# Turning x and context on VectorE in 32-row blocks instead of on TensorE, in a gated cross-attention and mixture-of-experts kernel

## The diff under test

x and ctx are loaded a second way: the column quarter g (128 columns) goes to partitions 32g to 32g+31, where a partition holds row s of each of the 16 blocks of 32 rows. VectorE's transpose works on square blocks of 32, so one instruction on `cut[:, :, c*32:(c+1)*32]` yields 128 partitions x 512 tokens. Partition 32g+i of chunk c then holds column 128g + 32c + i, and the weights are loaded in the same order of rows. The turned probabilities are all copied by ScalarE (`DVE_TURNS` is empty). The plain x stays resident in three buffers and is used for the residual too, so `x_again` is no longer loaded.

```diff
-DVE_TURNS = (1, 3, 5, 7, 9, 11, 13, 15)
+NB32 = S // HD
+DVE_TURNS = ()
...
-        x_sb = sb("x_sb", [P, 2, NT, D])
-        ctx_sb = sb("ctx_sb", [P, NT, D])
+        x_sb = sb("x_sb", [P, 3, NT, D])
+        x_cut = sb("x_cut", [P, NB32, P])
+        ctx_cut = sb("ctx_cut", [P, NB32, P])
...
-        A_STEPS = [("x", 0), ("x", 1), ("x", 2), ("x", 3), ("c", 0), ("c", 1), ("c", 2), ("q", 0), ("c", 3),
-                   ("g", 0), ("k", 0), ("v", 0)]
-        A_AT = {2: [("x", 0, 0), ("x", 1, 0)], 3: [("x", 2, 0), ("x", 3, 0)], 6: [("c", 0, 0)],
-                7: [("c", 1, 0), ("q", 0, 0), ("c", 2, 0), ("q", 0, 1)], 8: [("c", 3, 0)], 10: [("g", 0, 0)],
-                11: [("k", 0, 0)], 12: [("k", 0, 1)], 15: [("v", 0, 0)]}
+        A_STEPS = [("q", 0), ("g", 0), ("k", 0), ("v", 0)]
+        A_AT = {7: [("q", 0, 0), ("q", 0, 1)], 10: [("g", 0, 0)], 11: [("k", 0, 0)], 12: [("k", 0, 1)],
+                15: [("v", 0, 0)]}
+        X_TURN = {2: (0,), 3: (1,), 4: (2,), 5: (3,)}
+        C_TURN = {6: (0,), 7: (1,), 9: (2,), 10: (3,)}
...
+        x_cut_v = a["x"].rearrange("b (j s) (g m) -> b g s j m", s=HD, m=P)
+        c_cut_v = a["ctx"].rearrange("b (j s) (g m) -> b g s j m", s=HD, m=P)
...
+            def load_cut(to, of, done):
+                for g in range(PARTS):
+                    sp.dma_start(to[g * HD:(g + 1) * HD], of[g]).then_inc(done, 16)
...
-                    if s == T_LOAD and b + 3 < BATCHES:
-                        sp.wait_ge(a_made, count_at(b + 1, "x", ND - 1))
-                        sp.wait_ge(aggr_set, (b + 2) * NT)
-                        sp.dma_start(x_sb[:, (b + 3) % 2], x_v[b + 3]).then_inc(x_in[(b + 3) % 2], 16)
-                    if s == 10 and not (isinstance(b, int) and b + 2 >= BATCHES):
-                        since(sp, a_made, count_at(n, "c", ND - 1), passed)
-                        sp.dma_start(ctx_sb[:], c_v[b + 2]).then_inc(ctx_in, 16)
-                    if it := due(s, b, par, lives, [t - 4 for t in T_Y]):
-                        q, bb, _ = it
-                        since(sp, x2_set, bb * NT + q - 1, passed)
-                        sp.dma_start(x_again[:, q % 2], x_t[bb * NT + q]).then_inc(again_in[q % 2], 16)
+                    if s == 6 and b + 2 < BATCHES:
+                        sp.wait_ge(xT_set, (n + 1) * ND)
+                        load_cut(x_cut, x_cut_v[b + 2], x_cut_in)
+                    if s == T_LOAD and b + 2 < BATCHES and b >= 0:
+                        since(sp, x2_set, b * NT)
+                        sp.dma_start(x_sb[:, (b + 2) % 3], x_v[b + 2]).then_inc(x_in[(b + 2) % 3], 16)
+                    if s == 11 and b + 2 < BATCHES:
+                        sp.wait_ge(cT_set, (n + 1) * ND)
+                        load_cut(ctx_cut, c_cut_v[b + 2], ctx_in)
...
+            def turn_chunk(n, what, c):
+                to, cut, loaded, done = {"x": (xT, x_cut, x_cut_in, xT_set), "c": (cT, ctx_cut, ctx_in, cT_set)}[what]
+                dve.wait_ge(loaded, (n + 1) * 16 * PARTS)
+                if n > 0:
+                    if what == "x":
+                        dve.wait_ge(a_made, count_at(n - 1, "g", 0))
+                    else:
+                        dve.wait_ge(late_made, n)
+                nc.vector.transpose(to[:, c].rearrange("p (j t) -> p j t", t=HD), cut[:, :, c * HD:(c + 1) * HD])\
+                    .then_inc(done, 1)
...
-                        nc.vector.tensor_tensor(x2[:, q % 2], y_ps[:], x_again[:, q % 2], ALU.add).then_inc(x2_set, 1)
+                        nc.vector.tensor_tensor(x2[:, q % 2], y_ps[:], x_sb[:, bb % 3, q], ALU.add).then_inc(x2_set, 1)
+                    if b >= 0 and nxt:
+                        for what, at in (("x", X_TURN), ("c", C_TURN)):
+                            for c in at.get(s, ()):
+                                turn_chunk(b + 1, what, c)
...
-                if what in "cx":
...
-                    for t in range(NT):
-                        last = turn(bank[:, t * P:(t + 1) * P], of[:, t, k * P:(k + 1) * P])
-                elif what == "v":
-                    pe.wait_ge(a_hi, count_at(n, "c", ND - 1))
+                if what == "v":
+                    pe.wait_ge(cT_set, (n + 1) * ND)
```

More of the change, by code:

```diff
@@ L99, in attention_phase @@
         wo = sb("wo", [P, D])
+        wo_cut = sb("wo_cut", [P, ND, P])
         gate_w = sb("gate_w", [P, ND, HD])
@@ L126, in attention_phase @@
         oT = sb("oT", [P, HQ * P])
-        x_again = sb("x_again", [P, 2, D])
         x2 = sb("x2", [P, 2, D])
@@ L176, in attention_phase @@
         padded = sem("padded")
-        x_in = [sem(f"x_in{i}") for i in range(2)]
+        x_in = [sem(f"x_in{i}") for i in range(3)]
+        x_cut_in = sem("x_cut_in")
+        xT_set = sem("xT_set")
+        cT_set = sem("cT_set")
         gate_in = sem("gate_in")
@@ L184, in attention_phase @@
         ctx_in = sem("ctx_in")
-        again_in = [sem(f"again_in{i}") for i in range(2)]
         x2_out = [sem(f"x2_out{i}") for i in range(2)]
@@ L223, in attention_phase @@
         info_step = sem("info_step")
-        A_STEPS = [("x", 0), ("x", 1), ("x", 2), ("x", 3), ("c", 0), ("c", 1), ("c", 2), ("q", 0), ("c", 3),
-                   ("g", 0), ("k", 0), ("v", 0)]
-        A_AT = {2: [("x", 0, 0), ("x", 1, 0)], 3: [("x", 2, 0), ("x", 3, 0)], 6: [("c", 0, 0)],
-                7: [("c", 1, 0), ("q", 0, 0), ("c", 2, 0), ("q", 0, 1)], 8: [("c", 3, 0)], 10: [("g", 0, 0)],
-                11: [("k", 0, 0)], 12: [("k", 0, 1)], 15: [("v", 0, 0)]}
-        A_OUT = [2, 2, 3, 4, 6, 7, 8, 8, 9, 11, 13, 16]
-        FIRST_STEPS = [("c", 0), ("c", 1), ("c", 2), ("c", 3), ("k", 0),
-                       ("x", 0), ("x", 1), ("x", 2), ("x", 3), ("q", 0), ("v", 0), ("g", 0)]
+        A_STEPS = [("q", 0), ("g", 0), ("k", 0), ("v", 0)]
+        A_AT = {7: [("q", 0, 0), ("q", 0, 1)], 10: [("g", 0, 0)], 11: [("k", 0, 0)], 12: [("k", 0, 1)],
+                15: [("v", 0, 0)]}
+        A_OUT = [8, 11, 13, 16]
+        X_TURN = {2: (0,), 3: (1,), 4: (2,), 5: (3,)}
+        C_TURN = {6: (0,), 7: (1,), 9: (2,), 10: (3,)}
+        FIRST_STEPS = [("k", 0), ("v", 0), ("q", 0), ("g", 0)]
         NA = len(A_STEPS)
@@ L252, in attention_phase @@
         NCONST = 16
-        PREPARE_AT = {(-1, 2): "q", (-1, 3): "mask", (0, 1): "gate", (0, 6): "wo"}
+        PREPARE_AT = {(-1, 1): "q", (-1, 2): "mask", (0, 1): "gate", (0, 6): "wo"}
         GD, GP = 11, 5
@@ L279, in attention_phase @@
         T_NORM, T_LOAD = 9, 10
-        RING = [("x", 0, 0), ("x", 1, 1), ("x", 2, 0), ("x", 3, 1), ("late", 0, 1), ("c", 0, 0), ("c", 1, 1),
-                ("q", 0, 0), ("c", 2, 1), ("c", 3, 1), ("g", 0, 0), ("k", 0, 1), ("v", 0, 0)]
+        RING = [("late", 0, 0), ("q", 0, 1), ("g", 0, 0), ("k", 0, 1), ("v", 0, 0)]
         def ring_at(what, k):
@@ L317, in attention_phase @@
         x_v = a["x"].rearrange("b (t p) d -> b p t d", p=P)
-        c_v = a["ctx"].rearrange("b (t p) d -> b p t d", p=P)
-        x_t = a["x"].rearrange("b (t p) d -> (b t) p d", p=P)
+        x_cut_v = a["x"].rearrange("b (j s) (g m) -> b g s j m", s=HD, m=P)
+        c_cut_v = a["ctx"].rearrange("b (j s) (g m) -> b g s j m", s=HD, m=P)
         out_t = a["out"].rearrange("(n p) d -> n p d", p=P)
@@ L371, in _, with load_rows @@
         def _(sp):
-            sp.dma_start(ctx_sb[:], c_v[0]).then_inc(ctx_in, 16)
+            def load_cut(to, of, done):
+                for g in range(PARTS):
+                    sp.dma_start(to[g * HD:(g + 1) * HD], of[g]).then_inc(done, 16)
+            def load_rows(to, of, done):
+                for g in range(PARTS):
+                    sp.dma_start(to[g * HD:(g + 1) * HD],
+                                 of[g * P:(g + 1) * P].rearrange("(c i) m -> i c m", i=HD)).then_inc(done, 16)
+            load_cut(ctx_cut, c_cut_v[0], ctx_in)
+            load_cut(x_cut, x_cut_v[0], x_cut_in)
+            load_rows(mask_bias, a["wq"].rearrange("d h e -> d (h e)"), wq_in)
+            load_rows(wv_raw, a["wv"].rearrange("d h e -> d (h e)"), wv_in)
             sp.dma_start(x_sb[:, 0], x_v[0]).then_inc(x_in[0], 16)
-            sp.dma_start(mask_bias[:], a["wq"].rearrange("(c p) h e -> p c (h e)", p=P)).then_inc(wq_in, 16)
-            sp.dma_start(wv_raw[:], a["wv"].rearrange("(c p) h e -> p c (h e)", p=P)).then_inc(wv_in, 16)
             sp.wait_ge(consts_set, NCONST)
-            sp.dma_start(gate_w[:, :, 0:E], a["gate_w"].rearrange("(c p) e -> p c e", p=P)).then_inc(gate_in, 16)
+            load_rows(gate_w[:, :, 0:E], a["gate_w"], gate_in)
             sp.dma_start(x_sb[:, 1], x_v[1]).then_inc(x_in[1], 16)
@@ L552, in _ @@
         def _(act):
-            act.dma_start(wk_raw[:], a["wk"].rearrange("(c p) h e -> p c (h e)", p=P)).then_inc(wk_in, 16)
+            for g in range(PARTS):
+                act.dma_start(wk_raw[g * HD:(g + 1) * HD],
+                              a["wk"][g * P:(g + 1) * P].rearrange("(c i) h e -> i c (h e)", i=HD)).then_inc(wk_in, 16)
```

(46 more changed lines are left out.)

## The program it belongs to

```python
x = x + tanh(g_xattn[0]) * xattn(layernorm(x), ctx_1024, mask, Wq, Wk, Wv, Wo)
x = x + tanh(g_ffn[0]) * moe(layernorm(x), gate_w, gate_b, w1, b1, w2, b2)

def xattn(q_in, kv_in, mask, Wq, Wk, Wv, Wo):
    q = einsum('bsi,ihd->bshd', q_in, Wq)      # 16 heads, summed in fours to 4
    k = einsum('bsi,ihd->bshd', kv_in, Wk)     # 4 heads
    v = einsum('bsi,ihd->bshd', kv_in, Wv)
    ...
    scores = where(mask, einsum('bhsd,bhad->bhsa', q_g, k), -inf)
    attn = softmax(scores / HD ** 0.5, axis=-1)
    return einsum('bhsa,bhad->bhsd', attn, v) ... @ Wo
```

## The kernel as it stood

| | us |
|---|---|
| time, median of 3 runs (2408.09 to 2412.09) | 2411.86 |
| time of the profiled execution | 2407.23 |
| span of the profiled execution | 2405.5 |
| TensorE busy, share of the span | 2328.5 (97%) |
| VectorE busy | 1513.5 (63%) |
| ScalarE busy | 1300.9 (54%) |
| stretch of 37.15 us (300 to 337.15), one batch of the attention stage: TensorE busy | 37.15 |
| same stretch: VectorE busy | 28.65 |
| same stretch: ScalarE busy | 22.86 |
| same stretch: DMA share | 0.46 |

### Its profile

How to read it: one execution, slowest core, us unless ns; L and a number is a source line. 1 busy time by engine, 2 the same in 40 slices (tenths; PEclk the granted TensorE clock), 3 DMA queues, 4 the chain that set the end, 5 groups by cost and what they waited for, 6 DMA issues and landing times.

```text
span 2405.5 us, 38719 instructions
## 1 busy us (share of the span) xinstructions
PE 2328.5 (97%) x14045; PEld 1944.9 (81%) x14045; DVE 1513.5 (63%) x2576; ACT 1300.9 (54%) x2213; POOL 1242.2 (52%) x1360
## 2 busy tenths in 40 slices
PE   7999999999479999999999999999999999999998
PEld 4666666666269999999999999999998999999997
DVE  3778777777456565656656565665656565656653
ACT  3656566666245555555555555555555555555553
POOL 1345455454655455564654556564545556555541
PEclk9999999999769999999999999999999999999999
DMA  8454444433242424344443534344252525434342
GB/s 221 149 145 134 154 126 153 153 123 106 71 134 92 118 84 124 87 111 111 110 109 97 115 97 110 100 107 122 80 121 86 132 75 130 102 102 106 93 102 40
DMA packets 265036, 272.45 MB, mean 113 GB/s; under 512 B 38640, under 2 KB 171536, under 8 KB 264848
## 3 DMA queue, kind: packets, MB, share of 16 engines
q1 hardware_dynamic: 241600, 227.31, 32.2%
q0 software_dynamic: 22192, 42.15, 9.1%
q10 hardware_dynamic: 1056, 0.52, 0.1%
HBM read 209.97 MB, written 59.98 MB: 112 GB/s over the span
## 4 chain that ended last, share of the span: by engine, by line
PE 71%; DVE 0%; DMA 0%; POOL 0%; issue 0%; ACT 0%; ACTq 0%; DVEq 0%
PE y_ps L67 12%; PE y_ps L68 12%; PE y_ps L69 12%; PE bank_x L961 6%; PE bank_x L960 6%; PE bank_x L959 6%; PE bank_z L961 3%; PE bank_z L960 3%; PE bank_z L959 3%; PE bank_y L961 2%; PE bank_y L960 2%; PE bank_y L959 2%; PE bank_y L1433 1%; DMA y_sb<-xn_table,take 0%; POOL out_rows L1194 0%
## 5 line engine op out<-in xcount | busy, mean ns | idle before, releaser
L67 PE MATMUL y_ps<-w_hi,h_lo 128*128 128x512 f32 x1280 | 509.4, 398 | 1.1 <-DVE h_lo L1354 1.1
L68 PE MATMUL y_ps<-w_lo,h_hi 128*128 128x512 f32 x1280 | 504.0, 394 | 0.0
L69 PE MATMUL y_ps<-w_hi,h_hi 128*128 128x512 f32 x1280 | 498.8, 390 | 0.0
L1165 POOL TENSOR_TENSOR w_raw<-w_raw 128x256 f32<-128x256 f32 x127 | 122.2, 962 | 543.5 <-DMA w_raw<-in_w 543.5
L959 PE MATMUL bank_x<-x_hi,w_lo 128*128 128x320 f32 x1024 | 316.1, 309 | 4.1 <-DVE x_lo L1348 2.9
L1354 DVE SCALAR_TENSOR_TENSOR h_lo<-c_sb,h_hi 128x640 fp32r<-128x640 f32 x256 | 249.5, 975 | 110.4 <-ACT h_hi L1262 110.3
L961 PE MATMUL bank_x<-x_hi,w_hi 128*128 128x320 f32 x1024 | 318.0, 311 | 0.0
L960 PE MATMUL bank_x<-x_lo,w_hi 128*128 128x320 f32 x1024 | 317.3, 310 | 0.0
L1334 DVE TENSOR_TENSOR w_lo<-w_raw,w_hi 128x1792 fp32r<-128x1792 f32 x128 | 276.3, 2159 | 61.6 <-ACT w_hi L1227 61.4
L69 PEld LDWEIGHTS y_ps<-w_hi,h_hi 128*128 128x128 f32 x1280 | 240.5, 188 | 54.5
L67 PEld LDWEIGHTS y_ps<-w_hi,h_lo 128*128 128x128 f32 x1280 | 240.4, 188 | 36.5 <-DVE h_lo L1354 1.8
(11 more groups left out here) (177 smaller groups left out, 4911.4 us busy)
## 6 DMA issues: line engine op xcount, KB each, us to landing
w_raw<-in_w SPq DMA_DIRECT2D x256, 256.0 KB, 4.8
w_raw<-in_w SPq DMA_DIRECT2D x128, 512.0 KB, 3.8
ctx_sb<-in_ctx SPq DMA_DIRECT2D x16, 1024.0 KB, 8.1
x_sb<-in_x SPq DMA_DIRECT2D x16, 1024.0 KB, 5.3
x_again<-in_x SPq DMA_DIRECT2D x64, 256.0 KB, 3.2
out_rows<-x SPq DMA_DIRECT2D x64, 256.0 KB, 2.4
xn_table<-xn SPq DMA_DIRECT2D x64, 256.0 KB, 2.2
out_rows<-zeros SPq DMA_DIRECT2D x10, 256.0 KB, 7.4
```

The costliest lines, as they stand in the source:

```text
L67: nc.tensor.matmul(out, w_lo, x_hi, start=start, stop=False)
L68: nc.tensor.matmul(out, w_hi, x_lo, start=False, stop=False)
L69: return nc.tensor.matmul(out, w_hi, x_hi, start=False, stop=stop)
```

## Measured

The edit saved 0.78% of the run time.

The changed kernel took 2391.91 us (median of 4 runs, 2390.51 to 2393.72), the kernel before 2411.98 us (4 runs, 2408.09 to 2413.47). The ratio is 0.9922, with a 95% interval of 0.991 to 0.9934: 20.1 us, or 0.8%, faster. The profiled execution took 2390.51 us.

The account below looks back on a forecast made before the run. TensorE was taken to set the pace in the attention stage. About 28 us returned over 15 batches and perhaps 3 us at the start gave 2411.9 - 31 = 2381 us, range 2360 to 2404 us.

Parts of the forecast that it names:

- TensorE sets the pace, and 3.9 us of turns per batch go: Attention stage: TensorE is never idle, VectorE and ScalarE wait; removing 32 turns of x and ctx can free 3.9 us per batch.
- The loads of VectorE and ScalarE stay level, a transpose costs 0.6 to 0.7 us: Per batch, each engine loses eight copies; ScalarE gains eight of 0.592 us, VectorE eight transposes estimated at 0.6 to 0.7 us.
- Half of the 3.9 us is held back, about 1.9 us per batch return: Loop: waits for copies and exponentials leave about 1.9 us a batch, 28 us over the 15 batches prepared there.
- The wait for exponentials: Third group of a batch: turns of probabilities wait about 0.4 us for exponentials.
- at the start VectorE replaces cold TensorE turns, perhaps 3 us gained: Kernel start: VectorE takes the place of cold TensorE turns and their copies, gaining perhaps 3 us.
- the loads in small pieces hide: Loads in 512 B pieces are more numerous, but x_again's are gone and buffers are refilled some 25 us ahead.
- The strongest way to the other side: transposes of twice a copy's time: VectorE's first score passes come late, stores queue behind small packets: 0.7 us more per batch, near 2422 us; slower given 0.10.

## Afterwards

### Why the prediction was right in its direction and too high in its gain

The prediction was 2381 us, 31 us less than before; the change brought 20.1 us (2411.98 to 2391.91 us). The main cause of the outcome is the loop: without 32 TensorE turns a batch takes 35.33 instead of 37.09 us, which makes 26.1 us between the third score group and the last. The start took back 12.3 us of that in the profiled pair, and about 9.8 us over all profiled starts. (A batch has four score groups; each starts when TensorE makes the scores of four heads.)

- **TensorE sets the pace, and 3.9 us of turns per batch go.** Right in the first half: TensorE was busy 37.09 of 37.09 us, and did not idle at all. The 3.9 us can't be read off after the change: recorded busy time fell by 2.51 us, to 34.58, but part of TensorE's waiting now stands inside rows. The 16 turns of probabilities in the first group took 1.09 and 1.04 us before and 2.34 us after, as they wait for ScalarE's exponentials.
- **The loads of VectorE and ScalarE stay level, a transpose costs 0.6 to 0.7 us.** Right: 0.69 to 0.70 us each; VectorE 28.59 us per batch before and after, ScalarE 22.86 and 22.60. The layout depends on how VectorE turns: the Trainium skill, "VectorE: DVE Perf Modes", section "The three transpose paths", says that VectorE turns blocks of 32x32 one by one and not a full 128x128. This agrees with the case, where the columns had to be loaded by quarters to partition groups before one instruction could do 128x512.
- **Half of the 3.9 us is held back, about 1.9 us per batch return.** Right in size: 1.76 us per batch, 26.1 us in all for a forecast of 28. In the first group 0.62 us returned (7.81 to 7.19) for 0.4 forecast: the four score banks are free only when ScalarE has copied all four units, and the next scores started 0.05 us after that. In the second group 1.31 us returned (11.47 to 10.16), nearly all that its 12 turns took by the forecast's price (1.5 us). In the third nothing did; it grew by 0.17 us (9.14 to 9.31). The wait for exponentials, which was named, was not the only one there: VectorE's transposes put off its product with the inverse sums. With the transposes in the loop cut to one block of 32 rows (0.2 us each) the third group took 8.84 instead of 9.31 us, and the first stayed at 7.19.
- **The step that failed: at the start VectorE replaces cold TensorE turns, perhaps 3 us gained; and the loads in small pieces hide.** The sum had the turns and left out the arrival of the weights. The two cut loads, 2 MB in pieces of 512 B, now go ahead of wq, whose first load was issued at 7.2 us (at 1.9 before). By then GpSimd has issued, at 4.6 us, the write that fills a table for the expert stage, 80 KB in pieces of 8 bytes, and from 14 to 21 us all DMA engines together move 26 GB/s. wq arrived at 35.0 instead of 21.3 us, TensorE idled 22.5 us at a stretch, its granted clock fell to 0.50 (1.2 GHz), and the first scores started at 49.1 instead of 36.6 us. With that write held back until wq was in, wq arrived at 19.0 us, the first scores started at 29.8 us, and the kernel took 2381.4 us. The old kernel gains as much from the same edit (2401.7 us), because the write is in its way too; but there TensorE had ctx and x to turn while it waited. The difference between the two kernels stays at about 20 us (20.1 with the early write, 20.3 with the late one), since the later write hits the changed kernel's second cut of x, which arrives at 48.2 us; the third score group then starts 9.5 us later than in the old kernel with the same late write. Putting wq ahead of the cut of x only changed the load that came late: x came at 42.0 us, and the kernel took 2400.0 us. In the loop, loads did hide: no wait for them shows between 200 and 500 us.
- **The strongest way to the other side: transposes of twice a copy's time.** They took the time of a copy, so it did not come about. How little room VectorE has is shown by the run in which it kept its copies beside the transposes: it was busy 32.88 of 36.77 us per batch, the loop returned 3.0 us instead of 26.1, the start's loss remained, and the kernel took 2413.9 us, no faster than before.

The two halves of the change need each other. ScalarE's copies alone cost 9.9 us (2421.3 us), as ScalarE was then busy 26.43 us per batch instead of 22.86. The transposes alone brought 0.32 us per batch. Together they bring 1.76, since each makes on one engine the room that the other fills.

The last part, 3.2 us less between the last scores and the first expert product (61.62 to 58.43 us), was not forecast; that it made up for a part of the start's loss was luck. No run isolated it, and it varies: the profiled runs that differ from the changed kernel in the order of loads, the late write or the short transposes alone took 60.8, 57.1 and 57.4 us there. How much of the start's loss is the order, how much the 512 B pieces, and how much the extra megabyte of x loaded twice, stays open.

The Trainium skill, "DMA: Bandwidth & Descriptors", section "Issuing engines are not separate DMA queues", says that DMAs from any engine run on the same 16 DMA engines and interleave. The runs agree: a write issued by GpSimd decided when a load issued by SyncE arrived (wq at 35.0 us, and at 19.0 us with the write held back). The same page's section "Specifications" gives 512 B as the smallest transfer for the line rate. Here the changed loads, mostly pieces of 512 B, came in at 188 GB/s between 1 and 7 us where the old ones, mostly rows of 2 KB, came in at 275. Each changed load also goes to 32 partitions instead of 128, and no run separates the two, so it is not shown that the size of the pieces is the reason.

### What to carry to other kernels

When work moves off the engine that sets the pace, price the loop and the start apart. In the start, list what the first long product waits for, and what stands ahead of it on the DMA engines, writes of other engines included; the work that is taken away may have been filling that wait. When two engines are near their limits, a move to one may pay only together with a move away from it: time both halves alone before one is kept or dropped.

### What the runs showed of the hardware

- A write of 80 KB in pieces of 8 bytes, issued by GpSimd, slowed every load beside it for 7 us and more. Issued at 4.6 us (changed kernel), 13.8 us (old kernel) and 19.7 us (changed kernel), it was followed by slow spells from 14 to 21, 21 to 28 and 28 to 35 us, in which all 16 DMA engines together moved 26, 11 and 32 GB/s. Over all runs it was 11 to 32 GB/s, with a DMA share of 1.05 to 1.53. The write's own packets made up 0.14 to 0.53 of that share; packets of the loads made up the rest.
- With that write held back, the changed kernel's loads came in at 234 GB/s from 7 to 14 us and the old kernel's at 372. The changed ones are mostly pieces of 512 B to 32 partitions, the old ones mostly rows of 2 KB to 128.
- VectorE's transpose of fp32 blocks costs about what VectorE's copy of the same shape out of the score banks costs (0.677 us): 0.69 to 0.70 us for 128x512. For 128x32 it took 0.2 us.
